# One order of steps replaced by another in four engine programs of a fused attention and slot-routing kernel

## The diff under test

The bodies of all steps, their waits, the buffers and the launch are the same. What changes is the order in which TensorE, ScalarE, VectorE and GpSimd call them, before the loop, in the loop and after it; the first steps of each engine and the list of loads and stores stay. Below are the loop of all four engines and TensorE's steps after it; the steps of pairs 0 to 2 ahead of the loop, and those after it on the other engines, are reordered in the same way and are left out.

```diff
--- before.py
+++ after.py
@@ -619,42 +619,42 @@
...
             for it in range(3, 15):
                 p, n, f, m, g = it + 2, it + 1, it, it - 1, it - 2
                 xn_t(p, 0, 0); xn_t(p, 0, 1); gx_rz(m); e_t(n, 0); proj(p, 0, 0); proj(p, 0, 1); proj(p, 0, 2)
                 proj(p, 0, 3); xn_t(p, 1, 0); xn_t(p, 1, 1); gx_n(m); values(n, 0); xm_t(f, 0, 0)
-                logits(n, 1); out_mm(g, 1); e_t(n, 1); xm_t(f, 0, 1); proj(p, 1, 0); proj(p, 1, 1); e_t(n, 2)
+                logits(n, 1); out_mm(g, 1); xm_t(f, 0, 1); e_t(n, 1); proj(p, 1, 0); e_t(n, 2); proj(p, 1, 1)
                 proj(p, 1, 2); proj(p, 1, 3); values(n, 1); xm_t(f, 1, 0); xm_t(f, 1, 1); hidden(f, 0)
-                e_t(n, 3); values(n, 2); q_t(p); e_t(n, 4); hidden(f, 1); logits(n, 2); route(f); e_t(n, 5)
-                values(n, 3); z_t(p); rt_t(f); values(n, 4); al_t(m); values(n, 5); e_t(n, 6); slot_v(m)
-                e_t(n, 7); values(n, 6); values(n, 7); phi(p); gather(f); logits(p, 0); out_mm(m, 0); gi_t(f)
-            xm_t(15, 0, 0); xm_t(15, 0, 1); gx_rz(14); hidden(15, 0); xm_t(15, 1, 0); xm_t(15, 1, 1); gx_n(14)
-            hidden(15, 1); al_t(14); route(15); warm(3); rt_t(15); warm(4); warm(21); out_mm(13, 1)
+                values(n, 2); q_t(p); e_t(n, 3); e_t(n, 4); hidden(f, 1); logits(n, 2); route(f); e_t(n, 5)
+                values(n, 3); z_t(p); rt_t(f); values(n, 4); values(n, 5); e_t(n, 6); e_t(n, 7); slot_v(m)
+                al_t(m); values(n, 6); values(n, 7); phi(p); gather(f); logits(p, 0); out_mm(m, 0); gi_t(f)
+            xm_t(15, 0, 0); warm(3); xm_t(15, 0, 1); warm(4); xm_t(15, 1, 0); xm_t(15, 1, 1); hidden(15, 0)
+            gx_rz(14); hidden(15, 1); al_t(14); route(15); gx_n(14); rt_t(15); out_mm(13, 1); warm(21)
             gather(15); slot_v(14); gi_t(15); gx_rz(15); out_mm(14, 0); gx_n(15); al_t(15); out_mm(14, 1)
-            warm(2); slot_v(15); out_mm(15, 0); out_mm(15, 1)
+            slot_v(15); out_mm(15, 0); warm(2); out_mm(15, 1)
...
@@ -826,43 +826,43 @@
...
             for it in range(3, 15):
                 p, n, f, m = it + 2, it + 1, it, it - 1
                 ln_norm(p, 0); gi_copy(m); xn_high(p, 0, 0); xn_high(p, 0, 1); expo(n, 0); expo(n, 1)
-                expo(n, 2); v_high(p, 0, 0); ln_norm(p, 1); v_high(p, 0, 1); probs_t(n, 0); v_high(p, 0, 2)
+                expo(n, 2); v_high(p, 0, 0); ln_norm(p, 1); v_high(p, 0, 1); v_high(p, 0, 2); probs_t(n, 0)
                 rz_tanh(m); xn_high(p, 1, 0); expo(n, 3); v_high(p, 0, 3); xn_high(p, 1, 1); xm_copy(f, 0, 0)
-                n_tanh(m); probs_t(n, 1); xm_copy(f, 0, 1); v_high(p, 1, 0); v_high(p, 1, 1); expo(n, 4)
-                v_high(p, 1, 2); probs_t(n, 2); v_high(p, 1, 3); xm_copy(f, 1, 0); xm_copy(f, 1, 1)
-                expo(n, 5); charge(p); gelu(f, 0); probs_t(n, 3); probs_t(n, 4); q_copy(p); gelu(f, 1)
-                sine(p); rt_out(f); probs_t(n, 5); z_copy(p); expo(n, 6); expo(n, 7); probs_t(n, 6)
-                route_exp(f, 0); probs_t(n, 7); al_copy(m); route_exp(f, 1)
...
+                xm_copy(f, 0, 1); probs_t(n, 1); probs_t(n, 2); v_high(p, 1, 0); v_high(p, 1, 1); n_tanh(m)
+                v_high(p, 1, 2); expo(n, 4); v_high(p, 1, 3); xm_copy(f, 1, 0); expo(n, 5); charge(p)
+                xm_copy(f, 1, 1); gelu(f, 0); probs_t(n, 3); probs_t(n, 4); q_copy(p); gelu(f, 1); sine(p)
+                rt_out(f); probs_t(n, 5); z_copy(p); expo(n, 6); expo(n, 7); probs_t(n, 6); probs_t(n, 7)
+                route_exp(f, 0); al_copy(m); route_exp(f, 1)
...
@@ -1210,74 +1210,73 @@
...
             for it in range(3, 15):
                 p, n, f, m, g = it + 2, it + 1, it, it - 1, it - 2
-                weight_sum(m, 1); chosen(m, 1); slot_values(g); ln_stats(p, 0, 0); ln_stats(p, 0, 1)
-                lm_stats(f, 3); lm_stats(f, 4); attended(f, 6); ln_stats(p, 1, 0); lm_stats(f, 5); qk_full(n)
-                lm_stats(f, 6); attended(f, 7); gathered(m); ln_stats(p, 1, 1); row_max(n, 0); row_max(n, 1)
-                row_max(n, 2); finish(g, 0, 0); xn_low(p, 0, 0); xn_low(p, 0, 1); row_max(n, 3)
-                finish(g, 0, 1); lm_stats(f, 7); gates(m); v_low(p, 0, 0); inverse(n, 0); v_low(p, 0, 1)
-                v_low(p, 0, 2); probs_low(n, 0); candidate(m); xn_low(p, 1, 0); v_low(p, 0, 3)
-                xn_low(p, 1, 1); attended(n, 0); xm_low(f, 0, 0); finish(g, 1, 0); finish(g, 1, 1)
-                probs_low(n, 1); xm_low(f, 0, 1); v_low(p, 1, 0); row_max(n, 4); lm_stats(n, 0)
-                v_low(p, 1, 1); norm_sum(p, 0); row_max(n, 5); v_low(p, 1, 2); attended(n, 1); norm_sum(p, 1)
-                probs_low(n, 2); inverse(n, 1); v_low(p, 1, 3); xm_low(f, 1, 0); xm_low(f, 1, 1); new_slots(m)
-                lm_stats(n, 1); probs_low(n, 3); turns(p); attended(n, 2); probs_low(n, 4); inverse(n, 2)
-                row_max(n, 6); lm_stats(n, 2); row_max(n, 7); attended(n, 3); probs_low(n, 5); top(f, 0, 0)
-                top(f, 0, 1); top(f, 1, 0); top(f, 1, 1); shift(f, 0); shift(f, 1); attended(n, 4)
-                probs_low(n, 6); attended(n, 5); chosen(f, 0); probs_low(n, 7); inverse(n, 3)
-                weight_sum(f, 0)
...
+                slot_values(g); weight_sum(m, 1); attended(f, 6); chosen(m, 1); ln_stats(p, 0, 0)
+                ln_stats(p, 0, 1); ln_stats(p, 1, 0); lm_stats(f, 3); attended(f, 7); lm_stats(f, 4)
+                qk_full(n); ln_stats(p, 1, 1); lm_stats(f, 5); gathered(m); lm_stats(f, 6); row_max(n, 0)
+                finish(g, 0, 0); row_max(n, 1); row_max(n, 2); xn_low(p, 0, 0); xn_low(p, 0, 1); row_max(n, 3)
+                finish(g, 0, 1); gates(m); lm_stats(f, 7); v_low(p, 0, 0); inverse(n, 0); v_low(p, 0, 1)
+                probs_low(n, 0); v_low(p, 0, 2); candidate(m); xn_low(p, 1, 0); v_low(p, 0, 3); attended(n, 0)
+                xn_low(p, 1, 1); row_max(n, 4); xm_low(f, 0, 0); finish(g, 1, 0); finish(g, 1, 1)
+                norm_sum(p, 0); probs_low(n, 1); v_low(p, 1, 0); v_low(p, 1, 1); xm_low(f, 0, 1)
+                probs_low(n, 2); v_low(p, 1, 2); row_max(n, 5); v_low(p, 1, 3); lm_stats(n, 0); norm_sum(p, 1)
+                attended(n, 1); xm_low(f, 1, 0); xm_low(f, 1, 1); inverse(n, 1); new_slots(m); inverse(n, 2)
+                turns(p); probs_low(n, 3); lm_stats(n, 1); row_max(n, 6); attended(n, 2); row_max(n, 7)
+                probs_low(n, 4); lm_stats(n, 2); attended(n, 3); probs_low(n, 5); top(f, 0, 0); top(f, 0, 1)
+                top(f, 1, 0); shift(f, 0); top(f, 1, 1); attended(n, 4); shift(f, 1); probs_low(n, 6)
+                probs_low(n, 7); weight_sum(f, 0); inverse(n, 3); attended(n, 5); chosen(f, 0)
...
@@ -1444,21 +1443,21 @@
...
             for it in range(3, 15):
                 p, f, m = it + 2, it, it - 1
-                ln_scale(p, 0); ln_scale(p, 1); lm_scale(f, 0); lm_norm(f, 0); lm_scale(f, 1); lm_norm(f, 1)
-                square(p, 0); slot_change(m); square(p, 1); rnorm(p); phase(p); power(p, 0); power(p, 1)
-                shift8(f, 0); shift8(f, 1); power(p, 2); power(p, 3); alpha(f, 0); alpha(f, 1)
+                ln_scale(p, 0); ln_scale(p, 1); lm_scale(f, 0); lm_norm(f, 0); lm_scale(f, 1); square(p, 0)
+                lm_norm(f, 1); square(p, 1); slot_change(m); rnorm(p); phase(p); power(p, 0); power(p, 1)
+                power(p, 2); shift8(f, 0); power(p, 3); shift8(f, 1); alpha(f, 0); alpha(f, 1)
...
```

More of the change, by code:

```diff
@@ L621, in _ @@
             proj(1, 1, 0); z_t(0); proj(1, 1, 1); phi(0); proj(1, 1, 2); proj(1, 1, 3); logits(0, 0)
[L622 to L644, removed]
+            e_t(0, 0); q_t(1); e_t(0, 1); values(0, 0); e_t(0, 2); logits(0, 1); values(0, 1); e_t(0, 3)
+            values(0, 2); e_t(0, 4); logits(0, 2); xn_t(2, 0, 0); values(0, 3); e_t(0, 5); z_t(1)
@@ new lines, in _ @@
+            values(0, 4); xn_t(2, 0, 1); values(0, 5); e_t(0, 6); e_t(0, 7); proj(2, 0, 0); values(0, 6)
+            xn_t(2, 1, 0); proj(2, 0, 1); phi(1); xn_t(2, 1, 1); proj(2, 0, 2); proj(2, 0, 3); logits(1, 0)
+            xn_t(3, 0, 0); values(0, 7); proj(2, 1, 0); e_t(1, 0); e_t(1, 1); proj(2, 1, 1); proj(2, 1, 2)
+            logits(1, 1); xm_t(0, 0, 0); values(1, 0); e_t(1, 2); xm_t(0, 0, 1); proj(2, 1, 3); xn_t(3, 0, 1)
+            values(1, 1); e_t(1, 3); values(1, 2); logits(1, 2); xm_t(0, 1, 0); xm_t(0, 1, 1); hidden(0, 0)
@@ new lines, in _ @@
+            e_t(1, 4); values(1, 3); q_t(2); e_t(1, 5); hidden(0, 1); xn_t(3, 1, 0); values(1, 4); route(0)
+            e_t(1, 6); values(1, 5); z_t(2); proj(3, 0, 0); values(1, 6); e_t(1, 7); rt_t(0); xn_t(3, 1, 1)
+            proj(3, 0, 1); proj(3, 0, 2); proj(3, 0, 3); xn_t(4, 0, 0); values(1, 7); phi(2); xm_t(1, 0, 0)
+            proj(3, 1, 0); logits(2, 0); proj(3, 1, 1); proj(3, 1, 2); proj(3, 1, 3); e_t(2, 0); gather(0)
+            e_t(2, 1); xm_t(1, 0, 1); values(2, 0); logits(2, 1); gi_t(0); e_t(2, 2); e_t(2, 3); values(2, 1)
@@ new lines, in _ @@
```

(102 more changed lines are left out.)

65 lines of the change are left out of this document (25 added, 40 removed).

## The computation

```python
x = x + attn(layernorm(x))        # x: 32 x 512 x 256, float32
x = x + ffn(layernorm(x))

def attn(x):                      # q, shell, phi: the features that make query and key
    q = tanh(x @ W_charge.T + b_charge)[..., 0]
    shell = normalized(x @ W_shell.T + b_shell)
    proj = shell @ omega.T + rff_bias
    phi_s = concat(cos(proj), sin(proj)) * rff_scale
    phi = outer(mags * q ** (0, 1, 2, 3, 4), phi_s) @ W_combine.T
    A = softmax(causal(phi @ phi.T * decay / temp))
    return (A @ (x @ W_v.T + b_v)) @ W_out.T + b_out

def ffn(x):                       # 64 slots
    h = gelu(concat(x, slot_mean) @ w1.T + b1)
    alpha = softmax over the 8 largest of (h @ w2.T + b2) / tau_abs, else 0
    gi = (alpha.T @ x) / (alpha.sum(1) + 1e-8)
    S_new = GRU(gi, S)
    return (alpha @ (S_new @ wv.T + bv)) @ wo.T + bo
```

## Where the time went without the edit

| what | value |
|---|---|
| time, median of 3 runs (lowest, highest) | 738.65 us (736.4, 740.47) |
| profiled execution: time, span | 739.74 us, 737.9 us |
| TensorE matmul busy (PE) | 687.1 us, 93% of the span |
| VectorE busy (DVE) | 624.1 us, 85% |
| ScalarE busy (ACT) | 499.4 us, 68% |
| GpSimd busy (POOL) | 407.5 us, 55% |
| mean granted TensorE clock | 0.994 of full speed |
| chain that ended last, share by engine | PE 58%, DVE 17%, ACT 10%, issue 7%, POOL 4%, DMA 4% |

### Its profile

The page is one execution under the profiler, slowest core; times in us unless marked ns, Lnnn a source line. Parts: engine busy times, 40 slices in busy tenths (PEclk is TensorE's granted clock), DMA queues, the critical chain, the costliest instruction groups (busy, mean ns, idle before and its releaser), DMA issues.

```text
span 737.9 us, 15768 instructions
## 1 busy us (share of the span) xinstructions
PE 687.1 (93%) x4652; PEld 546.1 (74%) x4652; DVE 624.1 (85%) x1996; ACT 499.4 (68%) x1239; POOL 407.5 (55%) x861
## 2 busy tenths in 40 slices
...
DMA packets 49114, 54.11 MB, mean 73 GB/s; under 512 B 6212, under 2 KB 40582, under 8 KB 49030
## 3 DMA queue, kind: packets, MB, share of 16 engines
...
## 4 chain that ended last, share of the span: by engine, by line
PE 58%; DVE 17%; ACT 10%; issue 7%; POOL 4%; DMA 4%; SPq 1%; ACTq 0%; DVEq 0%; POOLq 0%
PE ps L340 15%; PE ps L314 9%; PE ps L509 5%; PE ps L432 4%; PE ps L573 4%; PE ps L406 4%; PE ps L494 4%; PE ps L385 4%; PE ps L460 3%; DMA xmT<-Z 3%; POOL Z L251 2%; ACT L724 2%; DVE El L934 2%; DVE lg L988 2%; PE ps L387 2%
## 5 line engine op out<-in xcount | busy, mean ns | idle before, releaser
L678 ACT ACTIVATE xn<-X,rs 128x255 f32<-128x255 f32 x128 | 66.2, 592 | 90.8 <-POOL rs L1300 90.7
L251 POOL TENSOR_TENSOR Z<-Z,QB 128x512 f32<-128x512 f32 x60 | 77.3, 1288 | 87.7 <-ACT Z L734 85.2
L432 PE MATMUL ps<-Vh,Eh 128*128 128x256 f32 x320 | 99.1, 310 | 12.4 <-DVE El L934 12.3
L340 PE MATMUL ps<-W1h,xh 128*128 128x354 f32 x256 | 88.8, 347 | 1.7 <-DVE Vl L890 1.2
L432 PE MATMUL ps<-Vh,El 128*128 128x256 f32 x320 | 89.6, 280 | 0.0
L432 PE MATMUL ps<-Vl,Eh 128*128 128x256 f32 x320 | 89.6, 280 | 0.0
L745 ACT ACTIVATE E<-ps,nmax 128x128 f32<-128x128 f32 (+3 forms) x128 | 67.6, 531 | 27.0 <-DVE nmax L926 25.8
L340 PE MATMUL ps<-W1l,xh 128*128 128x354 f32 x256 | 83.3, 325 | 0.0
L340 PE MATMUL ps<-W1h,xl 128*128 128x354 f32 x256 | 83.2, 325 | 0.0
L890 DVE TENSOR_TENSOR Vl<-ps,Vh 128x256 fp32r<-128x256 f32 x128 | 52.9, 415 | 30.8 <-ACT Vh L700 29.6
L934 DVE TENSOR_TENSOR El<-ps,Eh 128x128 fp32r<-128x128 f32 (+3 forms) x128 | 61.5, 480 | 15.7 <-ACT Eh L755 15.4
...
## 6 DMA issues: line engine op xcount, KB each, us to landing
...
```

The source lines that it names most:

```text
L251: e.tensor_tensor(Z[:, i + 1, :], Z[:, i, :], QB[:, :], ALU.mult).then_inc(s["zm"], 1)
L340: ins = e.matmul(p[:, 0:FEATS], x[:, d, c, t * 128:t * 128 + 128], w[:, c, :], start=j == 0, stop=j == 5)
L432: ins = e.matmul(p[:, 0:D], w[:, r % 2, j * 128:j * 128 + 128], v[:, (2 * k + d) % 4, j, :], start=z == 0, stop=z == len(parts) - 1)
L678: ins = e.activation(xn[:, d, t, 0:D - 1], X[:, b % NX, t, 0:D - 1], ACT.Identity, bias=rs[:, d, 2, t:t + 1], scale=rs[:, d, 1, t:t + 1])
```

## Timing with the edit

Change in run time: -2.5%.

The new order takes 720.78 us (median of 4 runs, 718.19 to 721.77) against 738.83 us (736.4 to 740.47): a ratio of 0.9753, 95% interval 0.9715 to 0.9791. The profiled execution of the new kernel has a span of 716.4 us, 21.5 us less than the 737.9 us of before; since the four executions of each kernel spread over some 4 us, the difference of the medians, 18 us, is the better size.

A forecast was written before the change was run, and what follows sets the result against it. The prediction took TensorE to bound the kernel. From 738.65 us it subtracted 4 us for better cover in the middle and 1 us at the ends, giving 734 us, rounded up for a new wait; range 724 to 747 us.

The forecast's parts named there:

- The slower case: Moving probs, xm_low and turns makes new TensorE waits, about 0.7 us in each of 12 iterations; start 1 us slower: 748 us.
- The step that failed: VectorE and GpSimd operations kept apart: single VectorE operations may shorten, only shrinking the same waits; no gain of its own counted.
- The gain of 4 us from TensorE's better cover: Pipelined middle: the last low-half probabilities get more cover in TensorE's order; half of their 8.2 us wait won, 4 us.
- The limit that the prediction drew: From 160 to 640 us, the change can win no more than TensorE's 18.9 us of idle time.
- The wait for QN: TensorE's 4.0 us wait in the middle for the charge ahead of q_t; opposing moves, so nothing counted.
- GpSimd's shift8 away from ahead of power(p, 2): Two shift8, 0.43 us together, leave the path through power and a DMA to phi; wins at most 1 us.
- The ends, 1 us: Outside 160 to 640 us, 1 us of TensorE's 32 us idle won; the first pairs' dependency chains stay.

## Review

### Why the prediction was wrong

The prediction was 734 us, with a range of 724 to 747 us and faster as the likeliest side; the kernel takes 720.8 us. The direction was right and the size was four times too small: 4.7 us forecast, 18 us measured, beyond the range. (The slower case that the prediction priced, 748 us, also lay outside that range, by 1 us.)

In what follows, chosen is VectorE's step that masks the routing weights, twice an iteration; new_slots is its step that makes the new slots; El is the low half of the probabilities, which VectorE writes and TensorE reads; QN is the charge, from ScalarE; the eleven iterations are those from phi(4) to phi(15), phi(k) being TensorE's last step for the features of pair k.

**The main cause.** Before, VectorE lost about 2 us of each iteration standing behind GpSimd: over the eleven iterations chosen and the two operations of new_slots took 22.6 + 9.3 + 9.3 = 41.2 us. They took 18.8 us in the kernel in which nothing but these steps was moved away from GpSimd's work, and 21.5 us in the new kernel. All three read two operands from SBUF; chosen, begun while a GpSimd operation on SBUF ran, ended only some 0.3 us after it, and took 1.02 us in the median instead of 0.415 us. With only the two chosen of the loop moved to where GpSimd stands still, all other lists untouched, the kernel takes 727.2 us instead of 738.0 us (ratio 0.9854, 0.9815 to 0.9893, which is 8 to 14 us). These two moves also let the last El of an iteration pass ahead of chosen; in the trace of the kernel before, the lost time alone (0.88 us there) is more than TensorE's wait for that El (0.56 us), so the lost time is the likelier part, but no run separates the two. With new_slots moved too, behind turns, the eleven iterations take 450.6 us in place of 464.3 us, as in the new kernel (451.6 us). With TensorE's and ScalarE's new loops alone they take 464.2 us, and the kernel 737.7 us. All four new loops together give 12.3 of the 18 us, and the new start 4.4 us.

**The step that failed** is: "Keeping VectorE and GpSimd operations apart may shorten single operations of VectorE, but VectorE is not the bound, and its faster operations only shrink the same waits." Two things are wrong in it. First, I gave the time lost behind GpSimd the size nothing without looking at one line: chosen stands in the trace of before at a median of 1.02 us, where other VectorE operations of 128x256 take 0.41 to 0.47 us. Second, "not the bound" was read from the busy share (461.1 of 480 us on TensorE against 427.8 us on VectorE). Each iteration was a cycle of both: what chosen had lost, the El behind it was late by, and TensorE waited. Waits for El were 10.0 of TensorE's 16.8 us of idle time in the eleven iterations, so VectorE's microseconds were largely the kernel's: where the two chosen moved and took 13.1 us less, the iterations became shorter by 8.9 us.

**The gain of 4 us from TensorE's better cover** (e_t(n, 6) and e_t(n, 7) together, al_t away from between values 4 and 5) was right as a mechanism and worth nothing in time. With only the loops of TensorE and ScalarE new, the waits for El in the eleven iterations fell from 10.0 to 5.6 us, and the time stayed (ratio 0.999, 0.9957 to 1.0023). Here the cover only moved the wait: 2.5 us came back as waits for the exponential and 2.0 us in TensorE's busy time. Beside shorter operations of VectorE the two orders took the waits for El to none, but the eleven iterations got no shorter by it either: 451.2 us with all four new loops, 450.6 us with three moves on VectorE alone.

**The limit that the prediction drew**, TensorE's 18.9 us of idle time from 160 to 640 us, holds: 11.4 us of it were won. It bounds the gain and tells nothing of its size; that had to come from what makes the waits.

**The wait for QN**: I counted nothing, as q_t comes ahead of e_t(n, 3) and charge also comes earlier. It fell from 4.9 us in the eleven iterations to none. With TensorE's and ScalarE's loops alone it was 5.1 us, so it was not charge's earlier place, but came with the changes on VectorE; with three moves on VectorE alone, which bring turns forward and free new_slots, it was gone as well, and with chosen alone moved it stayed at 4.9 us.

**GpSimd's shift8 away from ahead of power(p, 2)**, at most 1 us: it brought nothing that can be seen; the wait of phi for the DMA was 1.1 us before and 1.8 us after.

**The ends, 1 us**: the start brought more. With only the steps ahead of the loop new, the kernel takes 4.4 us less (ratio 0.9926, 0.9901 to 0.9951), and TensorE is idle ahead of phi(4) for 12.3 us in the mean of the three kernels with the new start, in place of 19.7 us in the five with the old one. Between 40 us and phi(4) the waits of phi for its DMA fell from 4.9 to 0.9 us, those for xmL from 1.7 us to none and those for QN from 1.4 us to none. It is hardly the time lost behind GpSimd: chosen and new_slots together took 4.6 us there before and 4.2 us after. Which step's new place does it wasn't tried. The end behind phi(15) stayed (75.4 and 76.0 us).

**The way to the slower side** (new head-of-line waits of 0.7 us in each iteration) did not come; the one new wait, for the exponential ahead of e_t, is 0.2 us an iteration.
